# A language-model tower, linear attention and routed experts on one core: five seams between stages reordered, and the key maximum moved from GpSimd to TensorE

### What does this kernel compute?

```python
x = emb_table[source]                                  # 2048 x 256
for i in range(6):                                     # tower
    z1 = (x @ Wq[i]) @ Wo[i].T
    a1 = _layernorm(z1 + x, ln1_w[i], ln1_b[i])
    z2 = relu(a1 @ ff_w1[i].T + ff_b1[i]) @ ff_w2[i].T + ff_b2[i]     # 1024 hidden
    x = _layernorm(z2 + a1, ln2_w[i], ln2_b[i])

# attention by random features, 16 heads of 64
dd = dn * data @ P.T; diag = sum(data * data) * 0.5 * dn * dn
qp = ratio * (exp(dd_q - diag_q - max(dd_q, -1)) + EPS)
kp = ratio * (exp(dd_k - diag_k - max(dd_k over everything)) + EPS)
out = (qp @ (kp.T @ v)) / (qp @ kp.sum(tokens));  h = x + out @ Wo + bo

# experts, on the layernorm of h: a shared one, and 2 of 7 routed
probs = softmax(xn @ wr.T + rb);  scores, idx = top_k(probs, 2);  scores /= scores.sum()
expert(v) = (silu(v @ g.T) * (v @ u.T)) @ d.T          # 704 hidden
h = h + shared(xn) + sum_e w_e * expert_e(xn)
```

### Which lines change?

Start: the second group's gather is awaited by TensorE and no longer by VectorE, ahead of the first statistics; the load of `w2` is issued after that gather; the first group's two turned copies are evicted by ScalarE and VectorE together, ahead of `w2h`. Tower to keys: the root and `group_apply(1)` come earlier on ScalarE and VectorE, and the first two key tiles are read in place instead of through a DMA. The key maximum over partitions is a TensorE transpose, a VectorE reduction and a one-column TensorE product instead of a GpSimd operation. Queries to shared: `turn_r` and `attended` change places, and the logits run as pairs 0-2, 3-4 and 5-7 between the first shared gates. Shared to routed: the first expert's low weights are loaded before the last gates are done, into the buffer that the shared weights do not overlap, and `down_low(0, 0)` comes later. The helper functions' other arguments follow.

```diff
-        lo = [lo0, lo1]
+        lo = [lo1, lo0]
@@ SyncE
-            sp.wait_ge(first_in[GT - 1], 16)
+            sp.wait_ge(gathered[0], 16 * GT)
             sp.dma_start(w2r[:], d["w2T"][0]).then_inc(w2_in, 16)
-            sp.wait_ge(gathered[0], 16 * GT)
...
                     if step == 0:
                         sp.wait_ge(ares_ok, NL * NG)
                         sp.wait_ge(z_done, NL * NG * 2)
-                        sp.wait_ge(ta2_ok, 1)
                     else:
                         sp.wait_ge(used, per * (NT - 1 + b))
-                    hnT_load(b, b)
+                        hnT_load(b, b)
...
             sp.wait_ge(slots_ok, 2)
+            sp.wait_ge(init_in, 16 * (NG - 1))
+            low_load(0, 0)
             sp.wait_ge(sgu_done, FIC * NG)
-            low_load(0, 0)
             sp.dma_start(wdn[:, LATE[1]:LATE[2]], d["wdn"][:, LATE[1]:LATE[2]]).then_inc(wdn_in, 16)
-            sp.wait_ge(init_in, 16 * (NG - 1))
             low_load(1, 1)
@@ GpSimd
-            pool.wait_ge(mx_step, 2)
-            pool.partition_all_reduce(mxa[:], mx1[:], P, RMAX).then_inc(mxa_ok, 1)
@@ TensorE
             mix(0)
             pe.wait_ge(xt_ok, KD)
+            pe.wait_ge(gathered[0], 16 * GT)
             turn_x(1, 1)
...
+            def in_place(t):
+                return lambda kc: tuple(x[:, t * D + kc * P:t * D + (kc + 1) * P] for x in (hnh, hnl))
...
             pe.wait_ge(wkql_ok, 1)
-            pe.wait_ge(wpkl_ok, 1)
             pe.wait_ge(ta2_evac, 2)
+            pe.wait_ge(ta2_ok, 1)
 
             def key_pair(i):
                 for b in range(2):
-                    pe.wait_ge(hnT_in[b], i * 32 + 32)
+                    first = isinstance(i, int) and i == 0
+                    if not first:
+                        pe.wait_ge(hnT_in[b], i * 32)
+                    tokens = in_place(b) if first else loaded(b)
                     for hf in range(2):
                         w = i * 4 + (2 * b + hf)
                         pe.wait_ge(sq_ok, w + 1)
-                        project(b, 2 * hf, (wkh, wkl), hf, k_done)
+                        project(tokens, 2 * hf, (wkh, wkl), hf, k_done)
+                        if first and b == 0 and hf == 0:
+                            pe.wait_ge(wpkl_ok, 1)
...
+            def maximum_over_partitions():
+
+                pe.wait_ge(mx_step, 2)
+                pe.wait_ge(sq_ok, 2 * NT + 1)
+                pe.wait_ge(kset, 3)
+                pe.transpose(bank[0][0:1, 0:P], mx1[:], ident[:]).then_inc(mxa_ok, 1)
+                pe.wait_ge(mx_step, 3)
+                pe.matmul(bank[0][:, P:P + 1], onesk[0:1, :], mxa[0:1, :], start=True, stop=True).then_inc(mxa_ok, 1)
...
+            pe.wait_ge(qsq_ok, 2 * NT + 1)
+            turn_r(0)
             attended(last, 1)
             pe.wait_ge(qe_ok, 2 * NT - 1)
-            for p in (0, 1):
-                turn_r(p)
+            turn_r(1)
...
-            for p in (4, 5, 6):
+            for p in (4, 5):
                 turn_r(p)
+            attended(last, 3)
+            turn_r(6)
             pe.wait_ge(h2_ok, NT + 1)
-            for p in (0, 1, 2, 3):
-                logits(p)
-            attended(last, 3)
-            for p in (4, 5, 6):
+            for p in (0, 1, 2):
                 logits(p)
...
             shared_gate(0)
             turn_r(7)
+            for p in (3, 4):
+                logits(p)
             shared_gate(1)
             pe.wait_ge(aw_in, 96)
-            logits(7)
+            for p in (5, 6, 7):
+                logits(p)
@@ ScalarE
                 if last and u == 3:
-                    for i in range(4):
+                    for i in range(3):
                         features_weights(i)
+                    root_group(1)
+                    features_weights(3)
                     normed_turned(0)
                     normed_turned(1)
-                    root_group(1)
...
+            act.wait_ge(vec_in, 16)
+            act.wait_ge(ta_done, 1)
+            for c in range(KD):
+                if c == 1:
+                    act.wait_ge(at_evac, 2)
+                act.activation(aTh[:, c, :], bank[4 + c][:], ACT.Identity, scale=colv[:, FC + c:FC + c + 1],
+                               bias=colv[:, FC + KD + c:FC + KD + c + 1]).then_inc(at_evac, 1)
             act.wait_ge(w2_in, 16)
             act.activation(w2h...)
-            act.wait_ge(vec_in, 16)
-            turned_a(0, 0, 0, 0, 4)
...
+            tokens_turned(0)
             q_exp(last, 3)
-            tokens_turned(0)
@@ VectorE
-            embed(1)
+            dve.sem_inc(xn_ok, 1)
             stats1(0, False)
             norm1(0, 0)
             low_embedded(1)
+            dve.wait_ge(vec_in, 16)
+            dve.wait_ge(ta_done, 1)
+            for n, c in enumerate((1, 0)):
+                if n == 1:
+                    dve.wait_ge(at_evac, 2)
+                dve.tensor_scalar(aTr[:, c, :], bank[4 + c][:], colv[:, FC + c:FC + c + 1], colv[:, FC + KD + c:FC + KD + c + 1],
+                                  ALU.mult, ALU.add).then_inc(at_evac, 1)
+            low(at_evac, 4, aTr[:], aTh[:], aTl[:], at_ok)
             low(w2h_ok, 1, w2r[:], w2h[:], w2l[:], w2_ok)
-            low(at_evac, 1, aTr[:], aTh[:], aTl[:], at_ok)
...
             group_stats(1)
+            group_apply(1)
             low_normed(0)
+            low(wp_evac, 4, wpk, wpkh[:], wpkl[:], wpkl_ok)
             low_normed(1)
-            low(wp_evac, 4, wpk, wpkh[:], wpkl[:], wpkl_ok)
-            group_apply(1)
...
             dve.tensor_reduce(mx1[:], mxk[:], AX.X, ALU.max).then_inc(mx_step, 1)
+            dve.wait_ge(mxa_ok, 1)
+            dve.tensor_reduce(mxa[0:1, :], bank[0][0:1, 0:P], AX.X, ALU.max).then_inc(mx_step, 1)
+            dve.wait_ge(mxa_ok, 2)
+            dve.tensor_scalar(nmx[:], bank[0][:, P:P + 1], -1.0, None, ALU.mult).then_inc(mx_step, 1)
             key_squares_sum(7, 3)
-            dve.wait_ge(mxa_ok, 1)
-            dve.tensor_scalar(nmx[:], mxa[:], -1.0, None, ALU.mult).then_inc(mx_step, 1)
             key_difference(7, 3)
...
             features(last, 3)
-            x_low(0)
             residual(last, 1)
             pair_stats(last + 1, 1)
             pair_aggr(last + 1)
+            x_low(0)
             pair_apply(last + 1)
...
             down_high(0, 0)
-            down_low(0, 0)
             products(0, 0)
             slots_low(0, 2)
+            down_low(0, 0)
             hidden_low(0, 0)
```

More of the change, by code:

```diff
@@ L21 @@
 AX = mybir.AxisListType
-RMAX = bass.bass_isa.ReduceOp.max
 ds = bass.ds
@@ L451, in _ @@
                         for b in range(2):
-                            sp.wait_ge(now, i * 4 + (2 * b - 2))
+                            if i > 1:
+                                sp.wait_ge(now, i * 4 + (2 * b - 2))
                             hnT_load(b, i * 2 + b)
@@ L828, in group @@
                     pe.wait_ge(h_evac, NL * NG * FC)
-                    pe.wait_ge(at_evac, NL * NG)
+                    pe.wait_ge(at_evac, NL * NG + 3)
                     for i in range(4):
@@ L865, in _, with project, loaded @@
                 turn_normed(i)
-            def project(b, dst, w, hf, done):
+            def project(tokens, dst, w, hf, done):
                 wh, wl = (x[:, :, hf * HALF:(hf + 1) * HALF] for x in w)
                 for kc in range(KD):
-                    mm = split_product(bank[dst][:], ((hnTh[b][:, kc, :], hnTl[b][:, kc, :]), (wh[:, kc, :], wl[:, kc, :])),
-                                       kc == 0, kc == KD - 1)
+                    mm = split_product(bank[dst][:], (tokens(kc), (wh[:, kc, :], wl[:, kc, :])), kc == 0, kc == KD - 1)
                 mm.then_inc(done, 1)
+            def loaded(b):
+                return lambda kc: (hnTh[b][:, kc, :], hnTl[b][:, kc, :])
+            def in_place(t):
+                return lambda kc: tuple(x[:, t * D + kc * P:t * D + (kc + 1) * P] for x in (hnh, hnl))
             pe.wait_ge(wkql_ok, 1)
-            pe.wait_ge(wpkl_ok, 1)
             pe.wait_ge(ta2_evac, 2)
+            pe.wait_ge(ta2_ok, 1)
             def key_pair(i):
                 for b in range(2):
-                    pe.wait_ge(hnT_in[b], i * 32 + 32)
+                    first = isinstance(i, int) and i == 0
+                    if not first:
+                        pe.wait_ge(hnT_in[b], i * 32)
+                    tokens = in_place(b) if first else loaded(b)
                     for hf in range(2):
@@ L885, in key_pair @@
                         pe.wait_ge(sq_ok, w + 1)
-                        project(b, 2 * hf, (wkh, wkl), hf, k_done)
+                        project(tokens, 2 * hf, (wkh, wkl), hf, k_done)
+                        if first and b == 0 and hf == 0:
+                            pe.wait_ge(wpkl_ok, 1)
                         pe.wait_ge(ddk_ok, w + 1)
-                        project(b, 2 * hf + 1, (wpkh, wpkl), hf, kd_done)
+                        project(tokens, 2 * hf + 1, (wpkh, wpkl), hf, kd_done)
```

(34 more changed lines are left out.)

### What does the profiler show before the change?

How to read it: one execution, slowest core, us unless ns; L and a number is a source line. 1 busy time by engine, 2 the same in 40 slices (tenths; PEclk the granted TensorE clock), 3 DMA queues, 4 the chain that set the end, 5 groups by cost and what they waited for, 6 DMA issues and landing times.

```text
span 1405.1 us, 25851 instructions
## 1 busy us (share of the span) xinstructions
PE 1361.3 (97%) x8554; PEld 1240.8 (88%) x8555; DVE 1067.4 (76%) x2022; ACT 738.4 (53%) x1393; POOL 469.2 (33%) x436
## 2 busy tenths in 40 slices
PE   6999999999999999999999799999999999999996
PEld 5999999999999999998888678888788889999996
DVE  5788888878878977988688776877656368878784
ACT  4655665575566656656432565777633323333332
POOL 6532242234223322343168303343405402222222
PEclk9999999999999999999999899999989999999998
DMA  7423113212311321210033322000072578777783
GB/s 218 150 90 108 67 48 124 92 47 94 121 47 64 110 87 47 100 66 27 23 138 110 128 68 87 30 22 30 1 322 97 191 268 256 255 251 247 243 250 95
DMA packets 46984, 169.27 MB, mean 120 GB/s; under 512 B 7089, under 2 KB 27185, under 8 KB 38353
## 3 DMA queue, kind: packets, MB, share of 16 engines
q1 hardware_dynamic: 30624, 117.27, 23.0%
q0 software_dynamic: 16304, 51.28, 12.8%
HBM read 118.96 MB, written 41.17 MB: 114 GB/s over the span
## 4 chain that ended last, share of the span: by engine, by line
PE 90%; DVE 3%; ACT 3%; issue 1%; DMA 1%; POOL 1%; POOLq 0%; DVEq 0%; ACTq 0%
PE bank L770 25%; PE bank L772 24%; PE bank L771 24%; PE bank L952 4%; PE bank L917 2%; PE bank L1072 2%; PE bank L742 1%; PE bank L764 1%; PE bank L923 1%; PE bank L943 1%; ACT hTr L1173 1%; PE bank L1019 1%; PE bank L708 1%; ACT hTh L1176 1%; PE bank L1091 1%
## 5 line engine op out<-in xcount | busy, mean ns | idle before, releaser
L1567 DVE TENSOR_TENSOR hTl<-hTr,hTh 128x512 fp32r<-128x512 f32 x192 | 203.8, 1085 | 64.5 <-ACT hTh L1176 64.4
L770 PE MATMUL bank<-w2h,hTh 128*128 128x256 f32 x768 | 221.4, 288 | 0.6 <-DVE hTl L1567 0.6
L549 POOL TENSOR_TENSOR ares<-an,rows_mem 128x1024 f32<-128x1024 f32 x24 | 85.1, 3545 | 396.4 <-DVE an L1535 396.4
L772 PE MATMUL bank<-w2h,hTl 128*128 128x256 f32 x768 | 217.1, 283 | 0.0
L771 PE MATMUL bank<-w2l,hTh 128*128 128x256 f32 x768 | 217.1, 283 | 0.0
L1173 ACT ACTIVATE hTr<-bank,colv 128x512 f32<-128x512 f32 x192 | 131.9, 687 | 123.1 <-PE bank L772 122.0
L770 PE MATMUL bank<-aTh,w1h 128*128 128x512 f32 x384 | 150.0, 391 | 1.1 <-DVE aTl L1567 1.1
L771 PE MATMUL bank<-aTl,w1h 128*128 128x512 f32 x384 | 149.7, 390 | 0.0
L772 PE MATMUL bank<-aTh,w1l 128*128 128x512 f32 x384 | 149.6, 389 | 0.0
L770 PEld LDWEIGHTS bank<-w2h,hTh 128*128 128x128 f32 x768 | 147.0, 191 | 1.0 <-DVE hTl L1567 0.8
L771 PEld LDWEIGHTS bank<-w2l,hTh 128*128 128x128 f32 x768 | 147.2, 192 | 0.1
(11 more groups left out here) (290 smaller groups left out, 3706.7 us busy)
## 6 DMA issues: line engine op xcount, KB each, us to landing
lo<-wg_lo SPq DMA_DIRECT2D x38, 1408.0 KB, 5.7
px<-in_wgu POOLq DMA_DIRECT2D x22, 448.0 KB, 4.8
wg_hi<-ph POOLq DMA_DIRECT2D x22, 448.0 KB, 2.9
wg_lo<-pl POOLq DMA_DIRECT2D x22, 448.0 KB, 4.3
wgh<-wg_hi SPq DMA_DIRECT2D x7, 1408.0 KB, 15.7
w1r<-in_w1T SPq DMA_DIRECT2D x6, 1024.0 KB, 4.8
w2r<-in_w2T SPq DMA_DIRECT2D x6, 1024.0 KB, 4.9
slots_x<-zero POOLq DMA_DIRECT2D x40, 130.0 KB, 4.8
```

Of the source, the lines that this page charges most:

```text
L549: pool.tensor_tensor(ares[b][:], an[b][:], ln1row[:, 0, ds(l * D, D)].unsqueeze(1).to_broadcast([P, GT, D]), ALU.mult)\
L770: pe.matmul(dst, wh, xh, start=first, stop=False, skip_group_check=shared)
L772: return pe.matmul(dst, wl, xh, start=False, stop=last, skip_group_check=shared)
L1567: dve.tensor_tensor(part, whole, high_part, ALU.subtract).then_inc(ok, 1)
```

### How fast was the old version?

| | |
|---|---|
| median of three executions | 1403.74 us |
| profiled execution: its own time | 1406.67 us |
| its span | 1405.1 us |
| TensorE busy | 1361.3 us (97%) |
| VectorE busy | 1067.4 us (76%) |
| ScalarE busy | 738.4 us (53%) |
| GpSimd busy | 469.2 us (33%) |
| mean granted TensorE clock | 0.985 of full |
| chain that ended last | TensorE 90%, VectorE 3%, ScalarE 3% |

### Did it help?

| | before | after |
|---|---|---|
| median | 1404.97 us (1402.4 to 1406.97, 4 executions) | 1390.76 us (1388.65 to 1394.84, 4 executions) |
| profiled execution: time, span | 1406.67, 1405.1 us | 1394.84, 1393.2 us |
| TensorE busy | 1361.3 us | 1358.0 us |
| mean granted clock | 0.985 | 0.990 |

A forecast was written before the change was run, and what follows sets the result against it. TensorE, busy 97% of the span, was taken as the bound; savings at five seams summed to 22.2 us, which against 1403.7 gave 1381.5, taken as 1382 us, range 1375 to 1391.

The forecast's parts named there:

- Start: First statistics and evictions: dropping an unused 2.49 us gather wait and splitting evictions over two engines ahead of w2h saves 2.4 us.
- Tower to keys: Between tower and key products: writing hn first removes TensorE's 3.5 us wait; with the clock staying up, minus 4.8 us.
- Shared to routed: From shared to routed experts, 1124 to 1140 us: asking sooner for the first expert's low weights saves 5 us.
- Key maximum: Reduction over partitions: replacing GpSimd's takes about 1.2 us instead of 5.5; with less half-clock time, minus 5 us.
- The part for the clock: Behind the key maximum: the shorter gap leaves less half-clock time, counted within the minus 5 us without its own size.
- Logits in three runs: Logits: runs of 24, 16 and 24 between 512-column gates keep most at full clock, minus 5 of a possible 7 us.
- The doubt about the first run: Logits: the first run, about 3 us long, was called borderline for staying at full clock.
- The way in which it could have ended slower: Each logits run pulls the clock down anew, 8 us lost, other waits eat remaining gains: about 1411 us; slower 0.01.

### Why was the prediction right in direction and too large?

The forecast was 1382 us, 22 us less than before; measured were 1390.76 us and a ratio of 0.9906, so about 13 us less; the time lies just inside the upper end of the stated range, 1375 to 1391. In the two profiled executions, 22.2 us of forecast gain became 11.9 us: at the start 1.4 us instead of 2.4, from the tower to the keys 4.8 as forecast, at the key maximum 4.0 instead of 5, at the logits 3.5 instead of 5, and from the shared to the routed experts a loss of 1.7 instead of a gain of 5; the rest of the kernel took 0.1 us more.

**The main cause of the gain**: TensorE bounds the kernel, and the change took away waits of TensorE at three seams and half-clock time with them. From the tower's last turn to the end of the shared products the profiled kernel became 12.3 us shorter (4.8, 4.0 and 3.5). Only the second of these was tested by itself. With the key maximum alone put back on GpSimd, TensorE's wait rose from 3.9 to 8.4 us, the stretch from the end of the key products to the first query product from 51.2 to 55.1 us, and the ratio to the kernel before from 0.9906 to 0.9974 (0.9949 to 0.9998).

- *Tower to keys, 4.8 us forecast*: 4.78 us measured. The normalised tokens were there in time, TensorE's wait of 3.5 us for them is gone, and the clock stayed at full speed. All seven traces with the change have this stretch at 128.0 to 128.2 us, against 132.9 in the one trace of the kernel before; no run undid this part alone.
- *Key maximum, 5 us forecast*: 4.0 us. The exchange from the last row maximum to the first exponential took 2.3 us, where it took 6.4. The part for the clock was mis-sized: the half-clock stretch shrank from 10.2 to 6.8 us, but by time in which TensorE idled. When the gap was filled with turns of the identity, the clock stayed up and the stretch was only 1.2 us shorter; TensorE then waited 0.65 us for VectorE's low parts.
- *Logits in three runs, 5 of a possible 7 us forecast*: 3.5 us in the profiled execution; in the six traces that have these three runs, the stretch from the first query product to the end of the shared products was 280.5 to 284.6 us against 288.1, on average 5.7 less. The forecast size lies within this spread, but the kernel before has one trace only, with 13.7 us at half clock, and how much that varies there is not known. The doubt about the first run was right: the clock fell 2.6 us after its start.
- *Start, 2.4 us forecast*: the widening began 2.9 us sooner, as forecast. A step left unsaid failed here, that everything behind would follow. VectorE still takes the split of `w2` and the second group's statistics first (these begin at 28.96 us, where they began at 28.98), so its first low part of hidden values began at 30.83 us instead of 32.35, only 1.5 us sooner. TensorE waited 1.4 us for these low parts, and 1.4 us of the gain were left. And the changed start can lose. In three of seven traces of kernels with it TensorE waited 5.0 to 5.1 us for the low parts, and the tower took 6.4 to 6.7 us longer than in the kernel after, so this start cost about 5 us against the kernel before. In these three, called the late form here, GpSimd's sum over the row parameters began behind VectorE's first low part instead of ahead of it.
- *Shared to routed, 5 us forecast*: 1.7 us lost. This is the main step that failed, with the largest error, 6.7 us. The prediction said that the first expert's low weights would be asked for sooner. It took this from the place of the load in SyncE's list and did not ask when its new condition is met. The buffer was changed for one that lies over output rows, so the load waited for the copy of these rows. The copy was issued behind 3.7 MB of down weights and took over 14 us; the load went out 1.3 us ahead of the end of the shared products instead of 5, and TensorE's wait rose from 1.7 to 4.65 us. With the copy issued ahead of the down weights the wait was gone, the seam took 5.2 us instead of 11.45 (9.75 in the kernel before), and the kernel 1387.59 us (ratio 0.9893, not to be told apart from 0.9906). With buffer and load put back alone the seam took 7.2 us. With the copy first, the seam gains 4.55 us on the kernel before, near the forecast 5.

The way in which it could have ended slower, a clock pulled down anew by each run of logits, was seen in part: the clock fell in two of the three runs in the profiled execution, and was at half for 10.2 us in all, against 13.7 before.

What stays open: the late form of the start was read in traces of experiments only, and no run forced or prevented it. The kernel after has one trace, of the early form; whether its other executions had the late one can't be told. Nor were the changes at the start, from the tower to the keys and at the logits undone, so their shares of the 13 us are from the traces. With the maximum on GpSimd the median was 10 us above that of the kernel after, of which the seam explains 4 and the late form, where it occurs, 6.

### What carries over to other kernels?

Before counting on an earlier load, follow its last wait to the transfer that satisfies it, and see what stands ahead of that transfer in the queues: here the order of three issues was worth 6 us at the seam in the traces. A seam that ends sooner on the bounding engine pays only as far as its helpers are ahead; list what each helper has to finish next. And where GpSimd and VectorE both read two operands from on-chip memory, look in several traces which of them comes first after an earlier start; here both orders occurred.

### What did the runs show of the hardware?

- A subtraction of 128x512 values took VectorE 0.68 us alone, and up to 4.1 us while GpSimd ran its sums. In eight traces the order went with the wait: where GpSimd's sum over the row parameters began 1.0 to 2.3 us before VectorE's first low part of hidden values, TensorE waited at most 1.6 us; where it began 0.3 or 0.6 us behind it, TensorE waited 5.0 or 5.1 us, and its clock was at half for 6.8 us. The Trainium skill, page "SBUF — State Buffer", section "Who interferes with whom", says that an instruction of VectorE with two inputs there contends with one of GpSimd that reads there, that the pair of ports they share is an exclusive lock, and that the order of issue decides who blocks. These traces agree: in the kernel after, the sum ran from 29.17 to 32.67 us, and a difference begun at 30.83 us took 2.40 us and ended at 33.23.
- The granted clock was either 1.00 or 0.50. After TensorE stopped at 684.9 us in the kernel before, it fell at 688.0; it fell as well during back-to-back products of 8 columns, 2.6 us into a run of 24, with TensorE shown as busy. In the one trace in which turns of the identity filled the gap of 3.9 us at the key maximum it stayed at 1.00; in the five traces with the same gap unfilled it was at half for 3.4 or 6.8 us. The Trainium skill, page "TensorE: Matmul & The Clock Gate", section "What's actually happening", has the clock follow how busy TensorE has been of late, with another number of slow products from run to run; this agrees with the same three runs of logits here, which had 0 to 10.2 us at half clock.
- A partition-wide maximum of one column took 5.5 us from the start of VectorE's last reduction to the start of the negation through GpSimd, and 1.3 us through a transpose, a reduction and a one-column product.
